# The first chunk's norm and fc1 ahead of the last output products

## What was changed

At the loop's end the first chunk's last turn and y move from units 251 and 254 to 248 and 250. VectorE instead of GpSimd adds and divides the last pair's step 29 (it did step 31 before, too). The first chunk's moments move from behind the loop to unit 251; its inverse root is GpSimd's power of -0.5 instead of ScalarE's root and a reciprocal; VectorE normalises in units 253 and 254; TensorE transposes h at unit 256. The four fc1 products of that chunk stand around the second chunk's turn and y. The second chunk's norm takes the power as well, and the first chunk's leaving norm. Work on w1's halves moves behind the second attention's softmax.

```diff
+    BY_VECTOR = (STEPS - 3, STEPS - 1)
+    SUMS_AT, NORMALISE_AT = ALL - 5, {ALL - 3: (0, 1), ALL - 2: (2, 3)}
-    LAST_AT = ((-5, "turn"), (-2, "y"))
+    LAST_AT = ((-8, "turn"), (-6, "y"))
...
+def shift_input(nc, dve, keep, c):
+    dve.wait_ge(ln["moments"], c + 1)
+    nc.vector.tensor_scalar(ln["shifted"][:, 1, tiles], ln["mv"][:, tiles, 1], 1.0 + EPS, EPS * EPS, ALU.mult, ALU.add)
+    nc.vector.tensor_scalar(ln["shifted"][:, 0, tiles], ln["mv"][:, tiles, 1], EPS, None, ALU.add).then_inc(ln["var_shifted"], 1)
+def inverse_root(nc, pool, keep, which, c):
+    pool.wait_ge(ln["var_shifted"], c + 1)
+    nc.gpsimd.tensor_tensor(ln["rstd"][:, which, tiles], ln["shifted"][:, which, tiles], ln["minus_half"][:], ALU.pow).then_inc(
+        ln["rooted"][which], 1)
+def fc1_product(nc, keep, bank, c, f):
+    nc.tensor.matmul(bank, keep["ffn"]["w1"][:, f * P:(f + 1) * P], keep["h_turned"](c), start=True, stop=True).then_inc(
+        keep["ffn"]["fc1_filled"], 1)
...
+            def turn_first_h():
+                pe.wait_ge(m_reduced, ALL)
+                pe.wait_ge(exp_done, ALL)
+                pe.wait_ge(ln["h_done"], 1)
+                for t in range(4):
+                    last = nc.tensor.transpose(bank_m[1][:, t * P:(t + 1) * P], keep["h"](t), ident[:])
+                last.then_inc(ln["turned"], 1)
...
+                if G == ALL:
+                    turn_first_h()
                 for g, lag in enumerate(LAGS):
                     if 0 <= G - lag < ALL:
                         times_v(G - lag, g)
-            keep_clock_up(nc, bank_m[1], ident, WARM[0])
+            pe.wait_ge(ln["turned_taken"], 1)
+            for f in range(2):
+                fc1_product(nc, keep, fc1_banks[f][:], 0, f)
             use_x(("turn", 1, PAIRS - 1))
-            keep_clock_up(nc, bank_m[1], ident, WARM[1])
+            fc1_product(nc, keep, fc1_banks[2][:], 0, 2)
             use_x(("y", 1, PAIRS - 1))
-            pe.wait_ge(ln["h_done"], 1)
-            for t in range(4):
-                last = nc.tensor.transpose(bank_m[0][:, t * P:(t + 1) * P], keep["h"][:, t, :], ident[:])
+            fc1_product(nc, keep, fc1_banks[3][:], 0, 3)
...
                 if rest == 0 and 1 <= step <= STEPS:
                     invert(step - 1)
+                    if step - 1 in BY_VECTOR:
+                        add_o(step - 1)
-                if G == ALL + SUMS_AT:
+                if G == SUMS_AT:
                     dve.wait_ge(x_free, x_use["y", 0, PAIRS - 1] + 1)
                     sums_of_input(nc, dve, keep, 0)
+                    shift_input(nc, dve, keep, 0)
+                if G in NORMALISE_AT:
...
+                    normalise_input(nc, dve, keep, NORMALISE_AT[G])
...
-            for f in range(NF):
-                fc1_product(0, f)
-            turn_h(1)
             fc2_product(0)
+            turn_h(1)
             for f in range(NF):
-                fc1_product(1, f)
+                second_fc1(f)
             fc2_product(1)
...
-            scores(0, 0)
+            for i in range(OWN):
+                scores(i, 0)
             turn_x(1)
-            scores(1, 0)
...
-            split_w1(3)
+            for n in range(1, W1_RING + 1):
+                split_w1(n)
```

More of the change, by code:

```diff
@@ L63, in sums_of_input @@
     sums_of_rows(nc, dve, keep["X"], ln["stats"], ln["mv"], range(4 * c, 4 * c + 4), c, ln["summed"], ln["moments"])
-def root_of_input(nc, act, keep, c):
+def shift_input(nc, dve, keep, c):
     ln, tiles = keep["ln_in"], slice(4 * c, 4 * c + 4)
[L69 to L72, removed]
@@ L75, in normalise_input @@
-def normalise_input(nc, dve, keep, c):
-    ln, tiles = keep["ln_in"], slice(4 * c, 4 * c + 4)
-    dve.wait_ge(ln["rooted"], c + 1)
-    nc.vector.reciprocal(ln["rstd"][:, :, tiles], ln["std"][:, :, tiles]).then_inc(ln["inverted"], 1)
-    dve.wait_ge(ln["inverted"], c + 1)
-    for t in range(4 * c, 4 * c + 4):
-        last = nc.vector.tensor_scalar(keep["h"][:, t, :], keep["X"][:, t, :], ln["mv"][:, t, 0:1], ln["rstd"][:, 1, t:t + 1],
-                                       ALU.subtract, ALU.mult)
-    last.then_inc(ln["h_done"], 1)
+    dve.wait_ge(ln["moments"], c + 1)
@@ new lines, in shift_input @@
+    nc.vector.tensor_scalar(ln["shifted"][:, 1, tiles], ln["mv"][:, tiles, 1], 1.0 + EPS, EPS * EPS, ALU.mult, ALU.add)
+    nc.vector.tensor_scalar(ln["shifted"][:, 0, tiles], ln["mv"][:, tiles, 1], EPS, None, ALU.add).then_inc(ln["var_shifted"], 1)
+def inverse_root(nc, pool, keep, which, c):
+    ln, tiles = keep["ln_in"], slice(4 * c, 4 * c + 4)
+    pool.wait_ge(ln["half_set"], 1)
+    pool.wait_ge(ln["var_shifted"], c + 1)
+    nc.gpsimd.tensor_tensor(ln["rstd"][:, which, tiles], ln["shifted"][:, which, tiles], ln["minus_half"][:], ALU.pow).then_inc(
+        ln["rooted"][which], 1)
@@ new lines, in normalise_input, with enter_ffn @@
+def normalise_input(nc, dve, keep, tiles):
+    ln, c = keep["ln_in"], tiles[0] // 4
+    dve.wait_ge(ln["rooted"][1], c + 1)
+    for t in tiles:
+        last = nc.vector.tensor_scalar(keep["h"](t), keep["X"][:, t, :], ln["mv"][:, t, 0:1], ln["rstd"][:, 1, t:t + 1],
+                                       ALU.subtract, ALU.mult)
+    if t % 4 == 3:
+        last.then_inc(ln["h_done"], 1)
+def enter_ffn(nc, dve, keep, c):
+    X, ln = keep["X"], keep["ln_in"]
+    dve.wait_ge(ln["h_done"], c + 1)
+    dve.wait_ge(ln["rooted"][0], c + 1)
+    for t in range(4 * c, 4 * c + 4):
+        last = nc.vector.tensor_scalar(X[:, t, :], X[:, t, :], ln["mv"][:, t, 0:1], ln["rstd"][:, 0, t:t + 1], ALU.subtract, ALU.mult)
+    last.then_inc(ln["entered"], 1)
@@ L86, in attend_heads, with silu_of @@
+def fc1_product(nc, keep, bank, c, f):
+    nc.tensor.matmul(bank, keep["ffn"]["w1"][:, f * P:(f + 1) * P], keep["h_turned"](c), start=True, stop=True).then_inc(
+        keep["ffn"]["fc1_filled"], 1)
+def silu_of(nc, act, keep, y, bank, c, f):
+    ffn, n = keep["ffn"], 4 * c + f
+    act.wait_ge(ffn["fc1_filled"], n + 1)
+    nc.scalar.activation(y, bank, ACT.Silu, bias=keep["cols"][:, COL_B1 + f:COL_B1 + f + 1]).then_inc(ffn["silu_done"], 1)
 def attend_heads(nc, a, keep, sem, block):
@@ L119, in attend_heads @@
     WARM_UP, WARM = 14, (4, 3)
-    SUMS_AT = 1
+    BY_VECTOR = (STEPS - 3, STEPS - 1)
+    SUMS_AT, NORMALISE_AT = ALL - 5, {ALL - 3: (0, 1), ALL - 2: (2, 3)}
+    QUARTER_AT = 100
     DEQUANT_AT, STAGE_AT = (98, 106, 114, 122), 12
     X_AT = {1: ("q", 0), 4: ("q", 1), 7: ("k", 0), 10: ("k", 1), 13: ("turn", 0), 16: ("y", 0), 18: ("turn", 1), 21: ("y", 1)}
-    LAST_AT = ((-5, "turn"), (-2, "y"))
+    LAST_AT = ((-8, "turn"), (-6, "y"))
     FIRST_USES = [("k", 0, 0), ("k", 1, 0), ("q", 0, 0), ("q", 1, 0)]
@@ L160, in attend_heads @@
         bank_v = [bank_s[0], bank_s[1], bank_o[0], bank_o[1]]
+        fc1_banks = [*bank_s, *bank_m]
+        h0 = t_lo["q"][0][:].bitcast(F32).rearrange("p (t d) -> p t d", d=P)
+        h0_turned = t_lo["k"][0][:].bitcast(F32)
+        y0 = [t[:].bitcast(F32) for t in (t_hi["q"][0], t_hi["k"][0], t_hi["q"][1], t_hi["k"][1])]
+        keep["h"] = lambda t: h0[:, t, :] if t < T // HALVES else keep["arena"][:, t * P:(t + 1) * P]
+        keep["h_turned"] = lambda c: keep["arena"][:, T * P + CH:T * P + 2 * CH] if c else h0_turned
+        keep["y0"] = y0
         first_banks = [bank_x, bank_m[0], bank_m[1], bank_o[2]]
@@ L392, in _ @@
                         times_v(G - lag, g)
-            pe.wait_ge(m_reduced, ALL)
-            keep_clock_up(nc, bank_m[1], ident, WARM[0])
+            pe.wait_ge(fq["dequantised"], fq["parts"])
+            pe.wait_ge(ln["turned_taken"], 1)
+            for f in range(2):
+                fc1_product(nc, keep, fc1_banks[f][:], 0, f)
             use_x(("turn", 1, PAIRS - 1))
-            keep_clock_up(nc, bank_m[1], ident, WARM[1])
+            fc1_product(nc, keep, fc1_banks[2][:], 0, 2)
             use_x(("y", 1, PAIRS - 1))
-            pe.wait_ge(ln["h_done"], 1)
-            for t in range(4):
-                last = nc.tensor.transpose(bank_m[0][:, t * P:(t + 1) * P], keep["h"][:, t, :], ident[:])
-            last.then_inc(ln["turned"], 1)
+            fc1_product(nc, keep, fc1_banks[3][:], 0, 3)
         @block.scalar
@@ L459, in _ @@
                     nc.scalar.activation(probs[:, G % RING, :], bank_s[G % 2][:], ACT.Exp, scale=SCALE).then_inc(exp_done, 1)
+                if G == ALL:
+                    act.wait_ge(keep["cols_in"], 32)
+                    nc.scalar.activation(keep["unused"][:], ln["eps"][:, 0:1], ACT.Silu)
                 for g, lag in enumerate(LAGS):
@@ L463, in _ @@
                         take_o(2 * (step - 1) + g)
-            root_of_input(nc, act, keep, 0)
+            for f in range(2):
+                silu_of(nc, act, keep, y0[f], fc1_banks[f][:], 0, f)
             take_turned(("turn", 1, PAIRS - 1))
[L466 to L469, removed]
+            for f in range(2, 4):
+                silu_of(nc, act, keep, y0[f], fc1_banks[f][:], 0, f)
```

(129 more changed lines are left out.)

## What the kernel has to compute

```python
x = layernorm(x + L0_attn(x))      # 2 x 1024 x 128, 16 heads of 64
x = layernorm(x + L0_ffn(x))       # int32 weights dequantised, silu
x = layernorm(x + L1_attn(x))      # one head of 128
x = layernorm(x + L1_ffn(x))       # shared + 8 routed experts, top 2

def L0_ffn(x):
    h = (x - mean(x)) * rsqrt(var(x) + 1e-5) * ln_gamma + ln_beta
    y = silu(h @ w1 + fc1_bias)            # 128 -> 512
    return x + 0.5 * (y @ w2 + fc2_bias)   # 512 -> 128
```

## Where the time went without the edit

| what | us |
|---|---|
| median of three runs | 416.48 (415.77 to 434.47) |
| the profiled execution's own time | 414.31 |
| its span, slowest core (core 7) | 412.0 |
| TensorE busy, whole span | 388.8 |
| VectorE / ScalarE / GpSimd busy | 352.4 / 257.8 / 282.6 |
| TensorE busy in 316 to 326 | 9.93 of 10.00 |
| TensorE busy in 330 to 336 | 4.43 of 6.00 |
| last products with V begin / last copy of their sums begins | 330.14 / 330.48 |
| output products of the second chunk end | 335.30 |
| adding 512 tokens / their moments (two forms) | 0.69 / 0.87 + 0.38 |
| granted TensorE clock of the cores, share of full | 0.994 to 0.999 |

### Its profile

How to read it: one execution, slowest core, us unless ns; L and a number is a source line. 1 busy time by engine, 2 the same in 40 slices (tenths; PEclk the granted TensorE clock), 3 DMA queues, 4 the chain that set the end, 5 groups by cost and what they waited for, 6 DMA issues and landing times.

```text
span 411.9 us, 12390 instructions; the slowest of 8 cores (410.4 to 412.0 us)
## 1 busy us (share of the span) xinstructions
PE 388.8 (94%) x3738; PEld 274.5 (67%) x3738; DVE 351.6 (85%) x668; ACT 257.8 (63%) x494; POOL 282.1 (68%) x314
## 2 busy tenths in 40 slices
PE   8989898999999999999999999999999978798895
PEld 7746565676677656666766676677667755767895
DVE  5789998899999999999999889988998766676786
ACT  4776655756666666666666756666666664564763
POOL 1755999999788877786866787666876605997000
PEclk9999999999999999999999999999999999899999
DMA  4760442133124204411431144024211100000000
GB/s 115 162 175 19 104 104 30 25 87 81 26 63 92 57 1 100 108 28 27 104 78 36 28 115 110 2 62 118 56 29 27 27 3 2 13 0 2 2 3 13
DMA packets 24207, 23.00 MB, mean 56 GB/s; under 512 B 6985, under 2 KB 15698, under 8 KB 24146
## 3 DMA queue, kind: packets, MB, share of 16 engines
q1 hardware_dynamic: 23858, 21.70, 22.2%
q10 hardware_dynamic: 288, 0.52, 0.4%
HBM read 9.34 MB, written 0.13 MB: 23 GB/s over the span
## 4 chain that ended last, share of the span: by engine, by line
PE 84%; DVE 6%; issue 4%; ACT 2%; POOL 2%; DMA 1%; DVEq 0%; POOLq 0%; ACTq 0%; SPq 0%
PE bank_m L315 13%; PE bank_o L356 13%; PE bank_s L333 12%; PE bank_s L326 12%; PE bank_o L358 7%; PE bank_x L291 4%; DVE maxes L476 3%; PE bank_s L797 2%; PE bank_x L284 2%; PE bank_x L271 2%; PE bank_s L791 2%; PE bank_x L277 2%; PE bank_s L47 2%; PE bank_x L274 2%; DMA qb<-negmax 1%
## 5 line engine op out<-in xcount | busy, mean ns | idle before, releaser
L459 ACT ACTIVATE probs<-bank_s 128x512 f32<-128x512 f32 x256 | 153.1, 598 | 92.3 <-PE bank_s L333 86.0
L633 POOL TENSOR_TENSOR probs_lo<-probs 128x512 f16<-128x512 f32 x157 | 171.0, 1103 | 46.7 <-ACT probs L459 46.7
L476 DVE TENSOR_REDUCE maxes<-bank_m 128x1 f32<-128x512 f32 x256 | 169.0, 680 | 15.8 <-PE bank_m L315 13.7
L356 PE MATMUL bank_o<-arena,probs 128*128 128x129 f16 x1024 | 122.5, 220 | 2.4 <-POOL probs_lo L633 2.3
L358 PE MATMUL bank_o<-arena,probs_lo 128*128 128x65 f16 x1024 | 115.7, 192 | 0.0
L356 PEld LDWEIGHTS bank_o<-arena,probs 128*128 128x128 bf16 x1024 | 93.8, 97 | 29.8 <-issue 11.8
L358 PEld LDWEIGHTS bank_o<-arena,probs_lo 128*128 128x128 f16 x1024 | 91.4, 97 | 21.4
L315 PE MATMUL bank_m<-ka,qa 128*128 128x512 f16 x256 | 97.5, 381 | 2.3 <-DVE maxes L476 2.0
L333 PE MATMUL bank_s<-qb,kb 65*128 65x512 bf16 x256 | 97.5, 381 | 2.0 <-DMA qb<-negmax 1.8
L326 PE MATMUL bank_s<-qa,ka 128*128 128x512 f16 x256 | 96.9, 378 | 0.0
L560 DVE TENSOR_TENSOR probs_lo<-probs 128x512 f16<-128x512 f32 x99 | 91.2, 923 | 3.1 <-ACT probs L459 3.1
(11 more groups left out here) (259 smaller groups left out, 550.2 us busy)
## 6 DMA issues: line engine op xcount, KB each, us to landing
moe_w<-in_moe_w SPq DMA_DIRECT2D x18, 256.0 KB
qa<-tq_hi SPq DMA_DIRECT2D x32, 128.0 KB, 2.4
ka<-tk_hi SPq DMA_DIRECT2D x16, 128.0 KB, 2.3
ka<-tk_lo SPq DMA_DIRECT2D x16, 128.0 KB, 2.3
kb<-tk_hi SPq DMA_DIRECT2D x16, 128.0 KB, 2.3
qb<-tq_lo SPq DMA_DIRECT2D x16, 128.0 KB, 2.4
probs<-in_xt ACTq DMA_DIRECT2D x2, 256.0 KB, 3.9
probs<-in_wv SPq DMA_DIRECT2D x2, 256.0 KB, 3.5
```

Source lines behind the costliest of these rows:

```text
L356: nc.tensor.matmul(bank[:, at:at + 2 * E + 1], hi[:, qs], v[:, 0:2 * E + 1], start=(kt == 0 and j == 0), stop=False, skip_group_check=True)
L459: nc.scalar.activation(probs[:, G % RING, :], bank_s[G % 2][:], ACT.Exp, scale=SCALE).then_inc(exp_done, 1)
L476: nc.vector.tensor_reduce(maxes[:, n % 2, j // HALVES, j % HALVES:j % HALVES + 1], bank_m[t % 2][:], AX.X, ALU.max).then_inc(m_reduced, 1)
L633: nc.gpsimd.tensor_tensor(probs_lo[:, G % RING, :], p, hi, ALU.subtract).then_inc(lo_pool, 1)
```

## Measured

The kernel now needs 1.4% more time.

The changed kernel takes 421.77 us (median; 421.27 to 422.02) against 416.12 of before: a ratio of 1.0142, 95% interval 1.0119 to 1.0165. One of the four runs before (434.47 us) was in a slower state of the chip, and every ratio here compares the fast runs alone. The changed kernel is slower by 1.42%, 5.9 us, where 1.7 us were to be won. In the profiled execution the cores now differ: 414.9 to 418.4 us, where before all stood at 410.4 to 412.0.

A forecast was written before the change was run, and what follows sets the result against it. The prediction took TensorE, working in program order, to bound the loop's end, with a serial chain through all engines behind it. Gains of 4.6 and 0.8 us (5.4) less 3.6 lost gave 1.7 us won: 414.8 us, range 411.0 to 418.5.

The forecast's parts named there:

- 3.6 us lost in the loop: Loop's end on TensorE: 2 us wait at unit 248, 1 us more wait for h, 0.5 us for h's transposes.
- The wait for the last pair's first half: TensorE at unit 248: there near 320.9 us, data ready near 322.9, so 2 us lost.
- The wait for h: TensorE before h's transposes: moments and normalising join VectorE's remaining residuals, so 1 us more wait.
- The transposes of h: TensorE in the loop: these transposes themselves take 0.5 us.
- the prediction's rival: Loop stalls reach 6 us through power and VectorE's queue, later w1 work costs 1 us: 418 us; no separate chance given.
- The gain up to the second chunk's fc1: From loop's end to that fc1: 11.1 us instead of 15.7, as first chunk's fc1 and silu fill waits; 4.6 won.
- The 1.5 us to transpose and copy: Last term of the 11.1 us chain from loop's end to the second chunk's fc1: 1.5 us.
- The 0.9 us for shift and power: Term of the same 11.1 us chain, between moments and normalising: about 0.9 us.
- The 0.8 us for the first chunk's leaving norm: This norm, 1.7 us, moves under the second fc1; the second chunk's norm still follows: 0.8 us more won.
- 1 us for work on w1 that comes later: Part of the rival: splitting w1 later delays the attention's quotient by 1 us.

## Looking back

### Why the prediction was wrong

**The main cause.** The kernel became slower, 421.77 us against 416.12 (a loss of 1.42%, 5.9 us), because the change put two waits into TensorE's gapless last units (9.93 of 10.00 us busy before), and on most cores TensorE's clock fell from 2.4 towards 1.2 GHz behind them. The waits stand ahead of the transposes of the last pair's first half and ahead of those of h, the first chunk's normalised tokens. With both waits gone (the transposes read data that was there) the kernel took 416.72 us, ratio 1.0040 (1.0021 to 1.0059): the loss fell from 1.42% to 0.40%, by 4.2 of the 5.9 us. With the waits kept and filled with dummy products (a third one, ahead of the second chunk's fc1, too), so that the clock stayed at 1.00 there, it took 418.29 us, ratio 1.0072 (1.0040 to 1.0103): about 3 us is the clock's share. The two shares overlap, since the clock falls behind the waits.

**The step that failed: 3.6 us lost in the loop.** The prediction summed two waits and the transposes of h to 3.6 us (its terms make 3.5, and its 5.4 - 3.6 is 1.8 rather than 1.7). On cores that kept the full clock the loop's last stretch, from VectorE's reciprocal for step 29 to that for the last step, went from 9.36 to 14.92 us, 5.6 more; on the slowest core it went to 17.88, 8.5 more. By terms:

- The wait for the last pair's first half was put at 2.0 us. Taken away alone, it gave back 2.72 us. The prediction took the division from a moment when GpSimd was idle (0.43 us); at unit 247 GpSimd works on a residual (the low part of the probabilities), and the division took 1.07.
- The wait for h was put at 1.0 us; taken away alone, it gave back 1.19.
- The transposes of h were put at 0.5 us as the only further cost; 1.64 us remain with both waits away. TensorE's additional work is 0.67 of them, near what was put, but 0.98 is idle time. There the chain runs through VectorE's moments, the power (1.35 us) and the normalising to the last residuals. The sum counted that queue only as a cause of the wait for h; the prediction's rival named the residuals too.
- The clock was not in the sum at all. Cores whose clock fell once in the loop needed 16.4 to 16.6 us, those where it fell twice 17.7 to 17.9. The slowest of eight cores sets the time, and in all four runs it was one with a mean clock of 0.986: another 3 us in the loop.

The Trainium skill ("TensorE: Matmul & The Clock Gate", Part 1) gives 1.2 and 2.4 GHz as the two states of TensorE's clock gate. The trace agrees: on the slowest core a score product of 512 columns took 0.22 us ahead of the first wait and 0.43 right behind it.

**The gain up to the second chunk's fc1: 4.6 us, of which 2.4 came.** From the last step's reciprocal to the beginning of that fc1 it was 14.6 us before and 12.25 after, on all eight cores. The mechanism held, since fc1 and silu of the first chunk do fill the waits of the last output. Two terms were too small. The 1.5 us to transpose and copy lack a table load of 1.28 us, which precedes ScalarE's first activation in its second program block. Before, that load stood ahead of the first chunk's silu, with another one; now the first activation is the copy of the second chunk's transposes. The 0.9 us for shift and power are too small as well: from the end of the moments to normalising took 1.6. Behind it comes the clock once more: TensorE idled 2.4 us ahead of this fc1, which began at a granted clock of 0.51 on the slowest core, so that the time from its beginning to the first silu was 1.54 to 2.15 us instead of 1.12. Up to that silu only 1.4 to 2.0 us were won. With one dummy activation ahead of the copy, the stage from the last reciprocal to that silu came to 12.16 us on all cores, 3.6 less than the 15.75 of before. The Trainium skill ("ScalarE: Activation LUTs", "What ACT_TABLE_LOAD costs") gives about 1283 ns for a table load; the trace's 1.28 us agrees.

**The 0.8 us for the first chunk's leaving norm** were sized about right: from the second chunk's first silu to the end of the span the median over the cores went from 64.55 to 63.8 us, in spite of a second fc1 at the lower clock. No run took this term by itself.

**The rival** of the prediction, stalls of 6 us in the loop, came close in size (5.6 at full clock), but gave 418 us, since it lacked the clock and kept the full gain behind. Its other part, 1 us for work on w1 that comes later, does not show: from the transposes for the second half of the leaving norm to the end took 50.3 to 50.8 us, before 50.2 to 51.8. That the time stayed within 2% of before, the likeliest outcome by the prediction's chances, says nothing for its mechanism, as 2% are 8 us here.

**What the reordering is worth.** Without the two waits and with the table load moved, the kernel took 413.60 us, ratio 0.9974 (0.9957 to 0.9991). So the reordering behind the loop is worth something, and the way in cost more (the runs without the waits leave parts of the result out). Not settled is why some cores keep their clock through the same wait; and the 1.64 us are split by the trace alone, not by a run.

### What to carry to other kernels

Work moved ahead into a loop that an in-order engine bounds without a gap is paid where that engine meets data not yet made: find for each moved instruction the producer's end in the trace, with the neighbours it will run beside, before counting the gain. Price a gap of 2 to 3 us on TensorE with the half clock that may follow it (here about 3 of 5.9 us), and on eight cores with the worst core. When the first instruction of a ScalarE program block changes, look where its table load now falls.

### What was not expected of the hardware

- The clock behind equal waits differs from core to core in one execution: with a gap of 2.69 us at unit 248, cores 0 and 1 stood at 0.62 and 1.00 in 324 to 327 us.
- GpSimd's power of 512 numbers (128 x 4) took 1.02 us, and 1.34 beside VectorE's residuals.
- A table load came at the first activation of a program block although the same function had just run (a silu ended at 343.00, the load began at 343.01).
